# Two passes over a 5120 x 5120 adjacency matrix: halved first loads, two e sets built by ScalarE and Pool, and an eighth turn in two halves

## The chip, the core and the metric

The kernel runs on one core of a Trainium2 chip. The metric is the device time of one launch in microseconds. TensorE (PE, with PEld for its weight loads), VectorE (DVE), ScalarE (ACT), GpSimd (POOL) and SyncE (SP, which here issues only transfers) each take their instructions in order and wait for one another through semaphores.

## The reference, cut to what matters

```
h = maximum(layernorm(x), 0)                     # x: 5120 x 64
u = par_u[0]*par_u[1] * (diag_u[:,None]*h[:2048] @ W_u) + h[:2048]
i = par_i[0]*par_i[1] * (diag_i[:,None]*h[2048:] @ W_i) + h[2048:]
e = concatenate([u, i])                          # 5120 x 64
z = adj @ (adj.T @ e)                            # adj: 5120 x 5120 float32
out = layernorm(z)*gamma + beta + h
result = x + out
```

## The kernel before, in words

adj is read once, in 10 panels of 512 columns. A panel is 40 tiles of 128 rows and comes in 10 groups of 4 tiles, one load of 1 MB a group, issued by SP (`load`, L217). Two panels fit in `nat`, so a load of panel k+2 waits until TensorE has finished with panel k. `order(k)` gives the order of the groups: 2 to 9 and then 0 and 1 for the first three panels. "First" to "tenth" below count groups of panel 0 in that order; the eleventh and twelfth groups are the first two of panel 1.

For each panel TensorE first **gathers** (L618): it sums `adj.T @ e` over the groups into `acc1`, eight matmuls a group (each is two entries in the trace). DVE then **turns** each gathered group in place by 32x32 blocks (`turn`, L445, one instruction a group). When a panel's ten groups are gathered, DVE turns the sum (`turn_g`, L452) into `g_turn`, and ACT (L346) and POOL (L265) spread it into `g_rep` with eight copies each. Then TensorE **scatters**: `main_step` (L627) for 32 of the 40 tiles, `lo_step` (L633) for the other 8. The first `main_step` of panel 0 needs eight turned groups and the first four copies of either engine; step 8 needs all. TensorE's list is written out by hand, so that gathers of panel 1 stand between scatter steps of panel 0.

Before the first gather, e must be built. Its 40 tiles come in six sets (`PRE`, of 4, 4, 8, 8, 8, 8 tiles). The steps of a set are: DVE's statistics (`pre_stats`), ACT's root (`pre_sd`), DVE's reciprocal and bias (`pre_scale`), ACT's relu, one instruction a tile (`pre_relu`, L318), TensorE's transposes (`pre_transpose`, L593), ACT's copy of them to SBUF (`pre_copy`, L326), TensorE's products with the weights (`pre_weights`, L606), and DVE's `e = coef * product + h`, one instruction a tile (`pre_e`, L437). The two pairs of banks for the products are used in turn, so `pre_weights` of set g waits for the e of set g-2. `coef` comes from `diag` by four small transposes (`pre_coef`, L584). From set 3 on, transposes and products stand between half gathers. `keep_clock` (L685) is a matmul on a constant tile whose result nobody reads; it fills TensorE's waits at the start, `WARM` of them ahead of everything. `ones` and the transposed sets (`hT1`) lie where the last-loaded group of panel 1 will come, so this load waits for e to be complete.

## Time and profile before

| | |
|---|---|
| three runs, us | 388.89, 390.3, 390.53 (median 390.3) |
| the profiled execution: its own time, its span | 390.05 us, 387.9 us |
| PE busy | 376.1 us, 97% of the span |
| DVE busy | 263.3 us, 68% |
| ACT, POOL busy | 58.6 us (15%), 50.8 us (13%) |
| DMA | 108.43 MB, mean 280 GB/s |
| mean granted clock of TensorE | 0.993 of full |

The profiled execution's own time is 2.15 us more than its span (what lies around the program), and 0.25 us under the median. Busy time of an engine is the sum of its instructions' intervals without their overlap. The interval of a matmul reaches into the next one, so the distance between starts is what one costs.

### The profile page before, as it was taken

The numbers are of one execution on the slowest core, as the hardware profiler recorded it, in microseconds if no ns is written. First come the engines' busy times: TensorE is split into PE (matmuls) and PEld (weight loads), VectorE is DVE, ScalarE is ACT, GpSimd is POOL, SyncE is SP. The second block draws the span as 40 slices with busy tenths as digits, with TensorE's granted clock in tenths as the row PEclk, the third lists the DMA queues.
The fourth block names the chain that finished last, engine by engine and source line by source line (L and its number), as shares of the span: only waits on it lengthen the run. The fifth ranks groups of instructions, "written<-read, shape, count | busy, mean of one in ns | idle before, by whom it ended". The sixth has DMA issues, their size and how long they took to land.

```text
span 387.9 us, 12629 instructions
## 1 busy us (share of the span) xinstructions
PE 376.1 (97%) x5904; PEld 225.0 (58%) x5904; DVE 263.3 (68%) x295; ACT 58.6 (15%) x157; POOL 50.8 (13%) x107
## 2 busy tenths in 40 slices
PE   8899999999999999999999999999999999999992
PEld 6566556556645645564565556456645655565881
DVE  5899997505972991597099439906970993498276
ACT  4870300300030030003002000300030030003122
POOL 3000301790030030003002000300030030003001
PEclk9999999999999999999999999999999999999997
DMA  8999994499949957991998499489919975970012
GB/s 276 387 387 387 387 387 115 142 388 387 376 141 390 386 187 272 387 387 51 385 387 308 152 388 387 162 307 386 380 55 393 386 270 197 387 286 3 3 51 90
DMA packets 55787, 108.43 MB, mean 280 GB/s; under 512 B 1870, under 2 KB 4494, under 8 KB 55736
## 3 DMA queue, kind: packets, MB, share of 16 engines
q1 hardware_dynamic: 55232, 107.22, 75.8%
q8 instruction: 46, 0.75, 0.8%
q0 software_dynamic: 192, 0.13, 0.3%
q10 hardware_dynamic: 312, 0.28, 0.2%
q14 instruction: 5, 0.04, 0.0%
HBM read 106.32 MB, written 1.31 MB: 277 GB/s over the span
## 4 chain that ended last, share of the span: by engine, by line
PE 86%; DMA 5%; ACT 4%; SPq 3%; DVE 1%; issue 1%
PE bank L618 39%; PE bank L627 31%; PE bank L633 8%; DMA nat<-in_adj 4%; PE bank L752 4%; ACT h_sb L318 3%; SPq L217 3%; DMA x_sb<-in_x 1%; PE bank L593 1%; PE bank L795 1%; PE bank L785 1%; PE bank L685 0%; PE bank L606 0%; DVE nat L548 0%; DVE st L406 0%
## 5 line engine op out<-in xcount | busy, mean ns | idle before, releaser
L445 DVE STREAM_TRANSPOSE nat<-nat 128x2048 f32<-128x2048 f32 x100 | 221.8, 2276 | 103.0 <-PE bank L618 103.0
L618 PE MATMUL bank<-nat,e_sb 128*64 128x256 f32 x1600 | 177.2, 380 | 0.2 <-DMA nat<-in_adj 0.2
L618 PEld LDWEIGHTS bank<-nat,e_sb 128*64 128x64 f32 x1600 | 113.0, 137 | 64.4 <-issue 8.4
L627 PE MATMUL bank<-nat,g_rep 32*64 32x512 f32 x2304 | 140.7, 590 | 0.0
L627 PEld LDWEIGHTS bank<-nat,g_rep 32*64 32x64 f32 x2304 | 52.5, 131 | 49.2 <-issue 45.2
L346 ACT COPY g_rep<-g_turn 32x256 f32<-32x256 f32 x80 | 32.2, 402 | 294.1 <-DVE g_turn L452 292.4
L265 POOL COPY g_rep<-g_turn 32x256 f32<-32x256 f32 x80 | 31.7, 396 | 281.0 <-DVE g_turn L452 274.7
L633 PE MATMUL bank<-nat,g_rep 32*64 32x256 f32 x1280 | 47.3, 374 | 0.2 <-issue 0.2
L633 PEld LDWEIGHTS bank<-nat,g_rep 32*64 32x64 f32 x1280 | 29.5, 132 | 29.0 <-issue 27.0
L752 PE MATMUL bank<-nat,g_rep 32*64 32x256 f32 x512 | 14.3, 375 | 0.0
L318 ACT ACTIVATE h_sb<-x_sb,nb,rs 128x64 f32<-128x64 f32 x40 | 13.9, 430 | 0.0
L752 PEld LDWEIGHTS bank<-nat,g_rep 32*64 32x64 f32 x512 | 12.0, 131 | 1.7
L685 PE MATMUL bank<-nat 128*128 128x256 f32 x24 | 8.8, 534 | 1.2 <-DVE nat L456 1.2
L437 DVE SCALAR_TENSOR_TENSOR e_sb<-bank,coef,h_sb 128x64 f32<-128x64 f32 x40 | 8.2, 273 | 0.5 <-PE bank L606 0.3
L406 DVE BATCH_NORM_STATS2 st<-x_sb 128x6 f32<-128x64 f32 x40 | 5.6, 208 | 3.2 <-DMA x_sb<-in_x 3.2
L685 PEld LDWEIGHTS bank<-nat 128*128 128x128 f32 x24 | 6.3, 274 | 2.4 <-DVE nat L456 1.2
L288 POOL TENSOR_TENSOR x_sb<-x_sb,h_sb 128x512 f32<-128x512 f32 x5 | 6.4, 1279 | 1.2 <-DVE nat L445 1.2
L290 POOL TENSOR_TENSOR x_sb<-x_sb,bet 128x512 f32<-128x512 f32 x5 | 6.4, 1278 | 0.4
L606 PEld LDWEIGHTS bank<-wts,nat 64*128 64x128 f32 x80 | 4.9, 187 | 2.3 <-issue 1.9
L593 PE MATMUL bank<-ident,h_sb 128*128 128x128 f32 x20 | 3.5, 288 | 2.4 <-ACT h_sb L318 2.4
L606 PE MATMUL bank<-wts,nat 64*128 64x64 f32 x80 | 5.8, 279 | 0.0
L452 DVE STREAM_TRANSPOSE g_turn<-bank 128x256 f32<-128x256 f32 x10 | 4.5, 450 | 1.5 <-PE bank L618 1.1
(52 smaller groups left out, 59.5 us busy)
## 6 DMA issues: line engine op xcount, KB each, us to landing
nat<-in_adj SPq DMA_DIRECT2D x100, 1024.0 KB, 14.3
result<-nat SPq DMA_DIRECT2D x4, 256.0 KB, 2.5
x_sb<-in_x SPq DMA_DIRECT2D x3, 256.0 KB, 5.1
x_sb<-in_x SPq DMA_DIRECT2D x1, 512.0 KB, 4.8
result<-nat ACTq DMA_DIRECT2D x1, 256.0 KB, 2.2
wts<-in_L_gnn_W_u POOLq DMA_DIRECT2D x2, 16.0 KB, 4.4
wts<-in_L_gnn_W_i POOLq DMA_DIRECT2D x2, 16.0 KB, 4.7
gam<-in_L_gnn_ln_gamma POOLq DMA_DIRECT2D x1, 32.0 KB, 2.9
```

The lines of the kernel that those rows point to most:

```text
L217: sp.dma_start(dst, src.rearrange("(p u) j -> p u j", u=SUB)).then_inc(loaded[k % 2][g], 16)
L265: nc.gpsimd.tensor_copy(g_rep[quad(q), k % 2, OCT * c:OCT * (c + 1), Q:d], g_turn[quad(2 * c + 1), :].rearrange("p (s i) -> p s i", i=Q)). ...
L318: i = nc.scalar.activation(h_sb[:, t, :], x_sb[:, t, :], ACT.Relu, bias=nb1[:, t:t + 1], scale=rs1[:, t:t + 1])
L346: nc.scalar.copy(g_rep[quad(q), k % 2, OCT * c:OCT * (c + 1), 0:Q], g_turn[quad(2 * c), :].rearrange("p (s i) -> p s i", i=Q)).then_inc(gA ...
L437: i = nc.vector.scalar_tensor_tensor(out=e_sb[:, at, :], in0=e_ps[g % 2][t % 2][:, t // 2, :], scalar=coef[:, at % SUB, at // SUB:at // SU ...
L445: nc.vector.transpose(a, a).then_inc(turned, 1)
L606: i = nc.tensor.matmul(e_ps[g % 2][c][:, t // 2, :], hT1[half(c), g % 2, t // 2, :], wts[half(c), side, :], start=(t < 2), stop=True, skip ...
L618: i = nc.tensor.matmul(acc1[k % 2][half(c), :], e_sb[:, t, :], nat[:, k % 2, t, WH * c:WH * (c + 1)], start=(k < 2 and t == GROUP * order( ...
L627: return nc.tensor.matmul(h_main[q][half(c), :], g_rep[quad(q), k % 2, i, :], a, start=(k == 0 and i == 0), stop=False, tile_position=(Q * ...
L633: return nc.tensor.matmul(h_lo[q][half(c), :], g_rep[quad(q), k % 2, i, :], a, start=(k == 0 and i < 2), stop=(k == last and i >= BLOCKS - 2),
L685: nc.tensor.matmul(bank[3][:, WH:W], ones[:, 0:P], ones, start=True, stop=True)
L752: return nc.tensor.matmul(h_main[q][half(c), PART * Q * part:PART * Q * (part + 1)], g_rep[quad(q), last % 2, i, :], nat[quad(q), last % 2 ...
```

## The change

Five things are changed, all in the part before panel 1 is gathered.

- The loads of panel 0's ten groups and of panel 1's first are each two loads of 512 KB (two of the four tiles each) with a semaphore each; `gather` waits for the half that it is about to read. All other loads stay as they were.
- e of sets 5 and 6 is no longer DVE's. ACT copies the product from PSUM to `e_sb` (`pre_hw`, two copies a set), and POOL multiplies by `coef` and adds h, with two instructions of 512 elements a set. `coef` is laid out by tile for this.
- DVE's list is reordered: both 4-tile sets first, the statistics of sets 5 and 6 together, one turn ahead of e of set 4 and then six turns in a row; the eighth turn is two instructions of half size, with `turn_g` between them.
- TensorE's list is reordered: nine `keep_clock` ahead of all, then the `coef` transposes; the products of sets 1 and 2 stand together, after both transposes; the first group is gathered whole before the transposes of set 3; and later halves stand one or two places earlier among transposes and products.
- Only one group of panel 1 is gathered before the first `main_step`; the second moves behind the eighth step.

```
-WARM = 7
+WARM = 9
+            def load_halves(k, g):
+                src = adj[GROUP * P * g:GROUP * P * (g + 1), W * k:W * (k + 1)].rearrange("(p u) j -> p u j", u=SUB)
+                for part, landed in ((0, half_in), (1, loaded)):
+                    u = GROUP // 2 * part
+                    sp.dma_start(nat[:, k % 2, GROUP * g + u:GROUP * g + u + GROUP // 2, :],
+                                 src[:, u:u + GROUP // 2, :]).then_inc(landed[k % 2][g], 16)
...
             for g in order(0):
-                load(0, g)
-            for g in order(1):
+                load_halves(0, g)
+            load_halves(1, order(1)[0])
+            for g in order(1)[1:]:
                 if g == order(1)[-1]:
-                    sp.wait_ge(e_ok, n_pre)
+                    sp.wait_ge(eP_ok, n_pre - E_DVE)
                 load(1, g)
...
+            def pre_e(g):
+                t, size = PRE[g]
+                rows = e_sb[:, t:t + size, :]
+                pool.wait_ge(coef_ok, 1)
+                pool.wait_ge(hwc_ok, 2 * (g - E_DVE + 1))
+                nc.gpsimd.tensor_tensor(rows, rows, coef[:, t:t + size].unsqueeze(2).broadcast_to([P, size, d]),
+                                        ALU.mult).then_inc(eP_step, 1)
+                pool.wait_ge(eP_step, g - E_DVE + 1)
+                pool.wait_ge(h_ok, g + 1)
+                nc.gpsimd.tensor_tensor(rows, rows, h_sb[:, t:t + size, :], ALU.add).then_inc(eP_ok, 1)
...
+            def pre_hw(g):
+                t, size = PRE[g]
+                act.wait_ge(hw_done, g + 1)
+                for c in range(2):
+                    nc.scalar.copy(e_sb[:, t + c:t + size:2, :], e_ps[g % 2][c][:, 0:size // 2, :]).then_inc(hwc_ok, 1)
...
+            pre_copy(3)
+            pre_relu(4)
+            pre_copy(4)
+            pre_relu(5)
+            pre_hw(4)
+            pre_copy(5)
+            pre_hw(5)
...
             first = order(0)
             turn(0, first[0])
             pre_e(3)
-            turn(0, first[1])
-            pre_e(4)
-            for g in first[2:4]:
+            pre_scale(5)
+            for g in first[1:7]:
                 turn(0, g)
-            pre_e(5)
-            for g in first[4:7]:
-                turn(0, g)
+            turn_part(0, first[7], 0)
             turn_g(0)
-            for g in first[7:]:
+            turn_part(0, first[7], 1)
+            for g in first[8:]:
                 turn(0, g)
```

On TensorE, where the sets are built, the rows of its list before are these. L593 are transposes, L606 products with the weights, L618 gathers (four a half), and in brackets stands what the row waits for. The piece runs from the products of set 2 to the first half of the second group.

```order
L606 MATMUL bank<-wts,nat 128x64 [waits hT1_ok]
L606 MATMUL bank<-wts,nat 128x64 x3
L618 MATMUL bank<-nat,e_sb 64x256 [waits loaded0_2,e_ok]
L618 MATMUL bank<-nat,e_sb 64x256 x3
L593 MATMUL bank<-ident,h_sb 128x128 [waits hT1_ok,h_ok]
L593 MATMUL bank<-ident,h_sb 128x128 x3
L618 MATMUL bank<-nat,e_sb 64x256 [waits loaded0_2]
L618 MATMUL bank<-nat,e_sb 64x256 x3
L606 MATMUL bank<-wts,nat 128x64 [waits hT1_ok,e_ok]
L606 MATMUL bank<-wts,nat 128x64 x7
L618 MATMUL bank<-nat,e_sb 64x256 [waits loaded0_3,e_ok]
L618 MATMUL bank<-nat,e_sb 64x256 x3
```

In the changed kernel the same place reads as follows (its lines are L647 transposes, L660 products, L678 gathers, L745 `keep_clock`).

```order
L660 MATMUL bank<-wts,nat 128x64 [waits hT1_ok]
L660 MATMUL bank<-wts,nat 128x64 x3
L745 MATMUL bank<-nat 128x256 x2
L678 MATMUL bank<-nat,e_sb 64x256 [waits half_in0_2,eV_ok]
L678 MATMUL bank<-nat,e_sb 64x256 x3
L678 MATMUL bank<-nat,e_sb 64x256 [waits loaded0_2]
L678 MATMUL bank<-nat,e_sb 64x256 x3
L647 MATMUL bank<-ident,h_sb 128x128 [waits hT1_ok,h_ok]
L647 MATMUL bank<-ident,h_sb 128x128 x3
L678 MATMUL bank<-nat,e_sb 64x256 [waits half_in0_3,eV_ok]
L678 MATMUL bank<-nat,e_sb 64x256 x3
L660 MATMUL bank<-wts,nat 128x64 [waits hT1_ok,eV_ok]
```

Two `keep_clock` now stand ahead of the first gather, and both halves of the first group stand ahead of the transposes of set 3.

On TensorE, at the end of panel 0's gathers, the last rows of its list before the first `main_step` (L627) are these in the kernel before.

```order
L618 MATMUL bank<-nat,e_sb 64x256 [waits loaded0_1]
L618 MATMUL bank<-nat,e_sb 64x256 x7
L618 MATMUL bank<-nat,e_sb 64x256 [waits loaded1_2]
L618 MATMUL bank<-nat,e_sb 64x256 x7
L618 MATMUL bank<-nat,e_sb 64x256 [waits loaded1_3]
L618 MATMUL bank<-nat,e_sb 64x256 x7
L627 MATMUL bank<-nat,g_rep 64x512 [waits gP_ok,gA_ok,turned]
L627 MATMUL bank<-nat,g_rep 64x512 x63
```

In the changed kernel (L687 is `main_step`) they are:

```order
L678 MATMUL bank<-nat,e_sb 64x256 [waits loaded0_1]
L678 MATMUL bank<-nat,e_sb 64x256 x3
L678 MATMUL bank<-nat,e_sb 64x256 [waits half_in1_2]
L678 MATMUL bank<-nat,e_sb 64x256 x3
L678 MATMUL bank<-nat,e_sb 64x256 [waits loaded1_2]
L678 MATMUL bank<-nat,e_sb 64x256 x3
L687 MATMUL bank<-nat,g_rep 64x512 [waits gP_ok,gA_ok,turned]
L687 MATMUL bank<-nat,g_rep 64x512 x63
```

One group of panel 1 stands between the last gather of panel 0 and the first `main_step`, where two stood.

## Rows read from the trace of the kernel before

**Rows 1.** The page: busy time, share of the span, instructions

```profile
PE 376.1 (97%) x5904; PEld 225.0 (58%) x5904; DVE 263.3 (68%) x295; ACT 58.6 (15%) x157; POOL 50.8 (13%) x107
```

**Rows 2.** Stretches: length, PE, PEld, DVE, ACT, POOL busy, clock, DMA share, GB/s

```profile
12.84:29.51 16.67, 14.89 (x146) 9.43 (x144) 16.12 (x69) 12.71 (x37) 0.00 (x0) 1.00 1.05 387
29.51:43.48 13.97, 13.97 (x131) 9.11 (x129) 13.59 (x17) 2.71 (x7) 2.37 (x7) 1.00 1.05 387
```

**Rows 3.** Waits of SP's queue: total us, times, longest

```profile
SPq L217 <- PE bank L627: 130.5, 8, 21.5
```

**Rows 4.** TensorE in order of time, start to 13 us: start, length, what

```profile
1.17 6.32 PE L685 MATMUL bank<-nat 128*128 128x256 f32 x14 [1.17 <-DVE nat L456]
8.11 0.41 PE L593 MATMUL bank<-ident,h_sb 128*128 128x128 f32 x2 [0.62 <-ACT h_sb L318]
8.36 1.89 PE L685 MATMUL bank<-nat 128*128 128x256 f32 x8
10.18 0.66 PE L606 MATMUL bank<-wts,nat 64*128 64x64 f32 x8
10.77 0.64 PE L584 MATMUL bank<-ident,diag 10*128 10x10 f32 x4
...
12.84 1.08 PE L618 MATMUL bank<-nat,e_sb 128*64 128x256 f32 x8
```

**Rows 5.** TensorE in order of time, sets 3 to 5

```profile
14.90 0.66 PE L593 MATMUL bank<-ident,h_sb 128*128 128x128 f32 x4 [0.98 <-ACT h_sb L318]
15.49 1.08 PE L618 MATMUL bank<-nat,e_sb 128*64 128x256 f32 x8
16.50 1.11 PE L606 MATMUL bank<-wts,nat 64*128 64x64 f32 x16
17.54 1.08 PE L618 MATMUL bank<-nat,e_sb 128*64 128x256 f32 x8
18.89 0.66 PE L593 MATMUL bank<-ident,h_sb 128*128 128x128 f32 x4 [0.27 <-ACT h_sb L318]
...
21.53 1.08 PE L618 MATMUL bank<-nat,e_sb 128*64 128x256 f32 x8
22.88 0.66 PE L593 MATMUL bank<-ident,h_sb 128*128 128x128 f32 x4 [0.27 <-ACT h_sb L318]
```

**Rows 6.** TensorE, the first eight main steps of panel 0

```profile
43.48 7.12 PE L627 MATMUL bank<-nat,g_rep 32*64 32x512 f32 x128
```

**Rows 7.** DVE in order of time, set 6 to the turned sum

```profile
31.70 1.58 DVE L437 SCALAR_TENSOR_TENSOR e_sb<-bank,coef,h_sb 128x64 f32<-128x64 f32 x8
33.20 6.68 DVE L445 STREAM_TRANSPOSE nat<-nat 128x2048 f32<-128x2048 f32 x3
40.14 0.45 DVE L452 STREAM_TRANSPOSE g_turn<-bank 128x256 f32<-128x256 f32 x1 [0.25 <-PE bank L618]
```

**Rows 8.** ACT and POOL in order of time: panel 0's spreading copies

```profile
40.62 3.38 ACT L346 COPY g_rep<-g_turn 32x256 f32<-32x256 f32 x8 [12.47 <-DVE g_turn L452]
...
40.74 3.59 POOL L265 COPY g_rep<-g_turn 32x256 f32<-32x256 f32 x8 [35.61 <-DVE g_turn L452]
```

**Rows 9.** POOL in order of time: its 512-element operations

```profile
73.78 1.27 POOL L288 TENSOR_TENSOR x_sb<-x_sb,h_sb 128x512 f32<-128x512 f32 x1 [1.23 <-DVE nat L445]
75.13 1.28 POOL L290 TENSOR_TENSOR x_sb<-x_sb,bet 128x512 f32<-128x512 f32 x1
```

**Rows 10.** Issues of the tenth and eleventh groups' loads: start, length

```profile
20.80 2.86 SPq L217 DMA_DIRECT2D nat<-in_adj  x1
...
23.71 2.56 SPq L217 DMA_DIRECT2D nat<-in_adj  x1
```

**Rows 11.** The same two loads, in that order: count, size, us to landing

```profile
nat<-in_adj SPq DMA_DIRECT2D x1, 1024.0 KB, 14.8
...
nat<-in_adj SPq DMA_DIRECT2D x1, 1024.0 KB, 14.4
```

More of the change, by code:

```diff
@@ L85, in gnn_kernel @@
         diag = sb("diag", [groups, GROUP * P])
-        coef = sb("coef", [P, SUB, groups])
+        coef = sb("coef", [P, tiles])
         par = sb("par", [groups, 2])
@@ L131, in gnn_kernel @@
         loaded = [[sem(f"loaded{b}_{g}") for g in range(groups)] for b in range(2)]
+        half_in = [[sem(f"half_in{b}_{g}") for g in range(groups)] for b in range(2)]
         ones_ok = sem("ones_ok")
@@ L331, in _ @@
             pre_relu(0)
-            for g in range(2, n_pre):
-                pre_sd(g)
-                pre_copy(g - 2)
-                pre_relu(g - 1)
-            pre_copy(n_pre - 2)
-            pre_relu(n_pre - 1)
-            pre_copy(n_pre - 1)
+            pre_relu(1)
+            pre_sd(2)
+            pre_copy(0)
+            pre_copy(1)
+            pre_sd(3)
+            pre_relu(2)
+            pre_copy(2)
+            pre_relu(3)
+            pre_sd(4)
+            pre_sd(5)
+            pre_copy(3)
[5 more added lines that the diff above has]
+            pre_hw(5)
             def spread_g(k):
@@ L445, in turn, with turn_part @@
                 nc.vector.transpose(a, a).then_inc(turned, 1)
+            def turn_part(k, g, part):
+                if part == 0:
+                    dve.wait_ge(p1_done, groups * k + order(k).index(g) + 1)
+                t = GROUP * g + GROUP // 2 * part
+                a = nat[:, k % 2, t:t + GROUP // 2, :].rearrange("p t j -> p (t j)")
+                i = nc.vector.transpose(a, a)
+                if part:
+                    i.then_inc(turned, 1)
             def turn_g(k):
@@ L460, in _ @@
             pre_diag()
+            pre_scale(1)
             pre_stats(2)
-            pre_scale(1)
             pre_stats(3)
@@ L612, in gather @@
                 first_t, size = (0, GROUP) if part is None else (part * GROUP // 2, GROUP // 2)
-                pe.wait_ge(loaded[k % 2][g], 16 * (k // 2 + 1))
+                apart = k == 0 or k == 1 and g == order(1)[0]
+                if part != 1 and apart:
+                    pe.wait_ge(half_in[k % 2][g], 16)
+                if part == 1 or not apart:
+                    pe.wait_ge(loaded[k % 2][g], 16 * (k // 2 + 1))
                 if k >= 2 and g == order(k)[0]:
@@ L616, in gather @@
                 for t in range(GROUP * g + first_t, GROUP * g + first_t + size):
+                    if part is None and apart and t == GROUP * g + GROUP // 2:
+                        pe.wait_ge(loaded[k % 2][g], 16)
                     for c in range(2):
@@ L684, in keep_clock @@
                 for _ in range(times):
-                    nc.tensor.matmul(bank[3][:, WH:W], ones[:, 0:P], ones, start=True, stop=True)
+                    nc.tensor.matmul(bank[6][:, WH:W], ones[:, 0:P], ones, start=True, stop=True)
             pe.wait_ge(ones_ok, 1)
```

65 lines of the change are left out of this document (37 added, 28 removed).

## The prediction

> **What bounds the kernel now.** I read the page first, then the table of stretches, then each engine in order of time around the change, and last the loads. TensorE is busy for 376.1 of 387.9 us [rows 1], so a change of order can win only what TensorE stands idle. From 29.51 to the first main step it has no idle time at all, and in the stretch in which e is built it is busy 14.89 of 16.67 us [rows 2]: 1.78 us idle. Ahead of that lie the start (1.17 us) and 0.62 us of waiting [rows 4]. SP's loads of later panels wait for TensorE's scatter steps [rows 3], so they move with TensorE: what the head of the program wins or loses is carried to the end unchanged. I therefore follow one quantity, the time at which the first main step of panel 0 can start (43.48 now, [rows 6]), corrected for the gather that is moved behind it.
>
> The unit prices: 16 half gathers (the fifth to the twelfth group) fill 13.97 us [rows 2], so a half costs 0.87. In [rows 5] four transposes cost 15.49 - 14.90 = 0.59, a half gather ahead of products 16.50 - 15.49 = 1.01, and the products of an 8-tile set 17.54 - 16.50 = 1.04. The small ones in [rows 4]: two transposes 0.25, a `keep_clock` (two entries) (10.18 - 8.36)/4 = 0.45, the products of a 4-tile set 0.59, the `coef` transposes about 0.6.
>
> **The change part by part.** *The start, up to the transposes of set 3.* The seven warming matmuls take 6.32 us, 0.90 each, and the later ones 0.45: the clock rises from its lower to its upper level somewhere around their end [rows 4]. The two added ones start at 7.3 (the 14 entries end at 7.49, the last one's tail of about 0.2 included) and take 0.9 us in all at the upper clock, so TensorE is free at 8.2. Then in order: `coef` 0.6, one filler 0.45, two transposes 0.25, two fillers 0.9, two transposes 0.25, one filler 0.45, two sets of products 1.2, two fillers 0.9: 5.0 us, so the first gather is at 13.2 against 12.84. A step of the kind that is spaced by itself costs about 0.1 less than my 0.45 (eight entries are 1.89 long with their tail), a change of kind about 0.1 more; these bound the start between 12.9 and 13.8. Then come two half gathers (1.74), where one stood, and the transposes of set 3 at 14.95, with 14.7 to 15.5 as bounds. Before, they waited for h of set 3 until 14.90. I take 15.15, between the middle of the bounds and the sum, since every gap in [rows 4] between kinds of work was positive: **0.25 us late**. ACT's loop then runs as before. It is what spaces the transposes by 3.99 us (14.90, 18.89, 22.88, each ended by ACT's relu [rows 5]), and ACT cannot copy set 3 before its transposes are done. So set 4's transposes come at 19.14 instead of 18.89; TensorE's own work in between (0.59 + 1.01 + 1.04 = 2.64) is no bound.
>
> *From there to the main steps.* Before, TensorE did 0.59 + 1.01 + 1.04 + 0.87 = 3.51 us in each 3.99 us loop and was idle 0.48; this shows as 21.53 + 0.87 = 22.40, then 22.88. It happens twice more (sets 5 and 6): 0.96 us. Now three half gathers stand in the loop instead of two, so it takes 4.38 us, more than ACT needs, and the idle time is gone: **0.96 us won**. From set 4's transposes to the first main step there were 43.48 - 18.89 = 24.59 us with 21 half gathers; now there are 19, so 24.59 - 1.74 - 0.96 = 21.89, and TensorE is ready for the main step at 19.14 + 21.89 = 41.03. The work that had to be done by then is 1.74 less, so the time to compare with is 43.48 - 1.74 = 41.74.
>
> *The wait that takes its place.* The last gather of panel 0 ended at 43.48 - 4 x 0.87 = 40.00. The turned sum began at 40.14 [rows 7], POOL's copies at 40.74, and its fourth was done at 40.74 + 4 x 3.59/8 = 42.54; ACT's at 40.62 + 4 x 3.38/8 = 42.31 [rows 8]. So main steps can start 2.54 us after the last gather. Two groups (3.49 us) covered this before; one group (1.74 us) does not. It is now bare: **0.80 us lost**. The last gather of panel 0 ends at 41.03 - 1.74 = 39.29, the main step starts at 41.83, that is 0.09 us later than 41.74.
>
> *What must not be late for this.* DVE: e of set 4 can start when its products end, 19.14 + 0.59 + 0.87 + 1.01 + 1.04 = 22.65. It takes 1.50 (33.20 - 31.70), its neighbour `pre_scale` some 0.35 (an estimate), six turns 6 x 2.23 = 13.4 and the half turn 1.1 [rows 7]: free at 39.0, and the sum is asked of it at 39.4. It has 0.4 us to spare; without the two sets taken from DVE (3 us) it would be 2.6 us late, which is what that part of the change is worth here: cover, no gain of its own. The second half turn (1.1) ends before the copies. ACT: its two more copies a set (0.42 each by [rows 8]) lie behind the last relu, where nothing is waited for but set 6's transposes: those start at 27.9, and ACT is free by 28.3, ahead of their end at 28.5. POOL: an operation took 1.27 or 1.28 [rows 9], a set 2.65 with the wait between. Set 5: relu of set 6 done 27.5, copies 28.3, e ready 31.0, wanted by the seventh group at 32.3. Set 6: products done 30.5, copies 31.4, e ready 34.05, wanted at 35.8. 1.3 and 1.75 us to spare.
>
> *The halved loads.* The tenth group landed at 20.80 + 14.8 = 35.6 and the eleventh at 23.71 + 14.4 = 38.1 [rows 10, 11]; their last halves are wanted at 38.4 and 40.15. Whole groups would be in time too, by 2.8 and 2.0 us, so the half semaphores win nothing. What they cost is between nothing and SP's and the queue's time for 11 more transfers; it is felt only beyond 2.0/11 = 0.18 us each. I take nothing: a load was issued every 2.9 us and 14.8 us in flight, so what one transfer pays by itself lies under its neighbours [rows 10, 11].
>
> The Trainium skill, page "DMA: Bandwidth & Descriptors", section "Bandwidth", speaks against the halving: it asks for transfers of 1 MiB or more, and its section "Anatomy of one DMA" gives about 2.0 us of fixed cost to each. By that, paid in series, 11 more transfers would put the eleventh group 22 us later; the rows show landings 2.5 us apart, so the trace does not bear the serial reading out.
>
> *Sum.* -0.96 + 0.25 + 0.80 = +0.09 us on the profiled execution's 390.05, which is 0.25 under the median of the runs shown: **390.1 us**, no change. Behind the main step nothing is added or removed; the moved gather costs the same 1.74 there.
>
> **The rivals.** (a) *POOL's e is late* (the other side by name: slower). The operations of [rows 9] ran with no turn beside them, while here DVE turns throughout. If each took twice as long, set 5 would be ready at 28.3 + 5.3 = 33.6, 1.3 us late, and set 6 at 38.9 against 35.8 + 1.3 = 37.1, 1.8 us more: 393.2 us. It decides from about 0.65 us more an operation. Against it: POOL's copies ran beside turns without a visible change in their spacing (0.45 [rows 8]). The Trainium skill, "SBUF — State Buffer", section "Who interferes with whom", has the two engines block one another only where DVE has two SBUF inputs or a two-port mode; a turn has one input, so by that rule (a) does not happen, and the sum stays. 0.05. (b) *The clock rises later*, so the added fillers run at 0.90 and some small steps too: set 3 about 0.9 us later, 391.0. For it: the rise lies at most a few tenths before the end of the seventh; against: the clock column reads 1.00 in the stretches [rows 2], and all after 8.11 is fast. 0.12. (c) *The halves cost the queue*: at 0.5 us each the eleventh group lands 5.5 us later, 3.5 us past its need, 393.6. 0.03. (d) *The copies are quicker to start and the start has no gaps*: set 3 on time or early and 0.3 us less bare wait, 389.3 us. 0.15. More cannot be won, since only 1.78 us is idle behind 12.84, of which 1.1 is the wait for set 3 that stays. My forecast: 0.65.
>
> **How the numbers follow.** 0.5% of this kernel is 1.95 us, about what a measurement can tell from no change. The forecast, (b) and (d) all lie within it. What is left is the scatter of runs (388.89 to 390.53): it puts the result under 388.35 at 0.06. Slower takes (a), (c) and a little scatter: 0.08. Same: 0.86. The range takes in (b) and (d) and the scatter: 388.8 to 391.4.
>
> **What would show it.** TensorE: the first gather at 12.9 to 13.8; no idle between the transposes of set 4 and the last gather; 0.5 to 1.1 us of idle before the first main step, ended by POOL's copies; the first main step within 0.5 us of 41.8. DVE waits 0.1 to 0.5 us ahead of the turned sum. ACT waits over 1 us for the transposes of set 3. POOL's four operations at 1.3 us. No wait of TensorE for a load. The prediction is wrong if the main step comes before 41, or if TensorE waits for POOL's e or a load.

## The result, and the profile after

The changed kernel took **392.59 us** (median of 7 executions, 391.30 to 393.13); the kernel before took 390.50 us on the same chip (7 executions, 388.89 to 391.35). The ratio is 1.0053, with an interval of 1.0034 to 1.0071: slower by about 2.1 us. The forecast of 390.1 us missed, and the result lies above its range of 388.8 to 391.4. Timed once more on another chip (`after_third`), the ratio was 1.0040 (1.0017 to 1.0063).

The page after, busy time and the two costliest TensorE lines (L678 gathers, L687 main steps), and the queue q8 that carries TensorE's instructions; the first row answers to [rows 1].

```profile
PE 376.7 (96%) x5910; PEld 228.0 (58%) x5910; DVE 260.1 (67%) x280; ACT 59.7 (15%) x161; POOL 55.2 (14%) x111
...
q8 instruction: 46, 0.75, 0.8%
...
L678 PE MATMUL bank<-nat,e_sb 128*64 128x256 f32 x1600 | 177.3, 380 | 0.2 <-DMA nat<-in_adj 0.2
...
L687 PE MATMUL bank<-nat,g_rep 32*64 32x512 f32 x2304 | 141.1, 589 | 2.5 <-issue 1.7
```

PE's busy time is almost unchanged, so the time went into gaps. TensorE in order of time, from the start to panel 0's first main step (it answers to [rows 4 to 6]):

```profile
1.17 6.58 PE L745 MATMUL bank<-nat 128*128 128x256 f32 x18 [1.17 <-DVE nat L513]
...
11.66 1.13 PE L745 MATMUL bank<-nat 128*128 128x256 f32 x4
12.72 1.95 PE L678 MATMUL bank<-nat,e_sb 128*64 128x256 f32 x16
14.60 0.66 PE L647 MATMUL bank<-ident,h_sb 128*128 128x128 f32 x4
...
18.59 0.65 PE L647 MATMUL bank<-ident,h_sb 128*128 128x128 f32 x4 [1.28 <-ACT h_sb L348]
19.18 1.95 PE L678 MATMUL bank<-nat,e_sb 128*64 128x256 f32 x16
...
22.09 1.08 PE L678 MATMUL bank<-nat,e_sb 128*64 128x256 f32 x8
23.11 0.65 PE L647 MATMUL bank<-ident,h_sb 128*128 128x128 f32 x4
...
30.26 10.58 PE L678 MATMUL bank<-nat,e_sb 128*64 128x256 f32 x96
41.65 7.13 PE L687 MATMUL bank<-nat,g_rep 32*64 32x512 f32 x128 [0.81 <-POOL g_rep L281]
```

The main step is at 41.65 where 41.83 was forecast, behind a bare wait of 0.81 us that POOL's copies end. Nothing in these 42 us is 2 us late. The other engines were in time too (DVE, ACT and POOL in order of time, beside [rows 7 to 9]; in brackets the idle time before and what ended it):

```profile
39.16 0.45 DVE L509 STREAM_TRANSPOSE g_turn<-bank 128x256 f32<-128x256 f32 x1 [0.61 <-PE bank L678]
```

```profile
15.30 0.58 ACT L356 COPY nat<-bank 128x512 f32<-128x512 f32 x1 [1.78 <-PE bank L647]
```

```profile
27.74 1.04 POOL L290 TENSOR_TENSOR e_sb<-e_sb,coef 128x512 f32<-128x512 f32 x1 [22.62 <-ACT e_sb L363]
28.86 1.27 POOL L294 TENSOR_TENSOR e_sb<-e_sb,h_sb 128x512 f32<-128x512 f32 x1
```

Next I looked for the first place at which the two traces part by 2 us. Panel 0's first narrow scatter matmul (`lo_step`) starts at 71.75 before and at 71.66 after:

```profile
71.75 1.50 PE L633 MATMUL bank<-nat,g_rep 32*64 32x256 f32 x48
```

```profile
71.66 1.72 PE L693 MATMUL bank<-nat,g_rep 32*64 32x256 f32 x56
```

The gathers of panel 2, the next work behind that scatter, start at 89.19 before and at 91.28 after. Before, TensorE ran through; after, it stood still twice. The gather's row of before, then all rows of after from 78 to 92 us with idle time, and the gather:

```profile
89.19 3.67 PE L618 MATMUL bank<-nat,e_sb 128*64 128x256 f32 x32
```

```profile
82.15 0.64 PE L687 MATMUL bank<-nat,g_rep 32*64 32x512 f32 x2 [0.83 <-issue]
...
88.56 2.79 PE L687 MATMUL bank<-nat,g_rep 32*64 32x512 f32 x36 [0.87 <-issue]
91.28 1.95 PE L678 MATMUL bank<-nat,e_sb 128*64 128x256 f32 x16
```

"Issue" means that no semaphore was waited for; that the instruction itself was not there is shown by the queue below. PEld (the weight loads) shows the same two places:

```profile
82.15 0.19 PEld L687 LDWEIGHTS bank<-nat,g_rep 32*64 32x64 f32 x2 [1.71 <-issue]
88.56 0.23 PEld L687 LDWEIGHTS bank<-nat,g_rep 32*64 32x64 f32 x15 [1.49 <-issue]
```

Two stretches of 2 us, before and then after (length, PE and PEld busy, DVE, ACT, POOL, clock, DMA share, GB/s); the clock is full in both, so it is not the cause:

```profile
80.00:82.00 2.00, 2.00 (x64) 1.35 (x56) 0.00 (x0) 0.00 (x0) 1.92 (x3) 1.00 1.05 396
88.00:90.00 2.00, 2.00 (x30) 0.83 (x17) 0.00 (x0) 0.00 (x0) 0.00 (x0) 1.00 1.06 388
```

```profile
80.00:82.00 2.00, 1.32 (x36) 0.37 (x17) 0.00 (x0) 0.00 (x0) 1.92 (x3) 1.00 1.02 371
88.00:90.00 2.00, 1.45 (x32) 0.86 (x33) 0.00 (x0) 0.00 (x0) 0.00 (x0) 1.00 1.04 384
```

What is late there can be read from the queues. The page has 46 transfers of 0.75 MB in all on the queue q8, which are 16 KB each, for 2 x 5910 = 11,820 instructions of TensorE, which are 257 a transfer. From one stall to the next (82.14 to 88.50) the trace has 127 weight loads, 127 matmuls and 2 semaphore instructions: 256 entries. I call the place between two such blocks of 256 a border. The transfer that the first stall waited for (queues of after, 79.8 to 81.2 us) came while the panel's loads filled the DMA engines:

```profile
q1 hardware_dynamic: 255, 0.51, 101.6%
q8 instruction: 1, 0.02, 4.0%
```

By the records of that queue it began at 79.86, which is 4.3 us after TensorE had passed the border of the block before it. Before, the same transfer began 2.9 us after its border (78.60), and the trace prints no idle time there. A transfer takes 0.9 to 1.1 us here, and the first instruction of its block starts another 1.2 to 1.6 us later, at both borders of all 18 traces of this document. So a block that TensorE works off in 5.0 to 5.8 us leaves little room for a transfer that begins 3 us late.

### The profile page after: what moved, and what is told of

Its sections match the earlier page's. It is cut to its first block, busy times and chain, and to the rows that moved or that the text cites. A ratio compares the mean times of both kernels' runs of the same rounds, so it can differ in the third digit from the quotient of the medians.

```text
span 390.5 us, 12647 instructions
## 1 busy us (share of the span) xinstructions
PE 376.7 (96%) x5910; PEld 228.0 (58%) x5910; DVE 260.1 (67%) x280; ACT 59.7 (15%) x161; POOL 55.2 (14%) x111
## 4 chain that ended last, share of the span: by engine, by line
PE 82%; DMA 7%; SPq 6%; ACT 1%; issue 1%; DVE 1%; POOL 0%; POOLq 0%
PE bank L678 36%; PE bank L687 29%; DMA nat<-in_adj 7%; PE bank L693 7%; SPq L225 6%; PE bank L814 4%; PE bank L745 2%; PE bank L660 1%; PE bank L647 1%; ACT h_sb L348 1%; PE bank L857 1%; PE bank L847 1%; POOL g_rep L281 0%; DVE nat L602 0%; PE bank L840 0%
## 5 line engine op out<-in xcount | busy, mean ns | idle before, releaser
L492 DVE STREAM_TRANSPOSE nat<-nat 128x2048 f32<-128x2048 f32 x99 | 219.3, 2275 | 107.2 <-PE bank L678 107.2
L678 PE MATMUL bank<-nat,e_sb 128*64 128x256 f32 x1600 | 177.3, 380 | 0.2 <-DMA nat<-in_adj 0.2
L678 PEld LDWEIGHTS bank<-nat,e_sb 128*64 128x64 f32 x1600 | 112.9, 137 | 65.4 <-issue 8.4
L687 PE MATMUL bank<-nat,g_rep 32*64 32x512 f32 x2304 | 141.1, 589 | 2.5 <-issue 1.7
L687 PEld LDWEIGHTS bank<-nat,g_rep 32*64 32x64 f32 x2304 | 54.4, 131 | 50.3 <-issue 45.0
L693 PE MATMUL bank<-nat,g_rep 32*64 32x256 f32 x1280 | 50.6, 375 | 0.8 <-issue 0.8
L693 PEld LDWEIGHTS bank<-nat,g_rep 32*64 32x64 f32 x1280 | 31.6, 132 | 28.8 <-issue 26.3
L814 PE MATMUL bank<-nat,g_rep 32*64 32x256 f32 x512 | 14.3, 375 | 0.0
L814 PEld LDWEIGHTS bank<-nat,g_rep 32*64 32x64 f32 x512 | 11.9, 131 | 1.7
L745 PE MATMUL bank<-nat 128*128 128x256 f32 x30 | 10.0, 487 | 1.2 <-DVE nat L513 1.2
L745 PEld LDWEIGHTS bank<-nat 128*128 128x128 f32 x30 | 7.0, 249 | 2.5 <-DVE nat L513 1.2
L484 DVE SCALAR_TENSOR_TENSOR e_sb<-bank,coef,h_sb 128x64 f32<-128x64 f32 x24 | 5.0, 276 | 2.2 <-PE bank L660 2.1
L660 PEld LDWEIGHTS bank<-wts,nat 64*128 64x128 f32 x80 | 4.9, 187 | 1.9 <-issue 1.9
L660 PE MATMUL bank<-wts,nat 64*128 64x64 f32 x80 | 5.5, 278 | 0.0
L290 POOL TENSOR_TENSOR e_sb<-e_sb,coef 128x512 f32<-128x512 f32 x2 | 2.1, 1043 | 23.7 <-ACT e_sb L363 23.7
```

The costliest lines, as they stand in the source:

```text
L492: nc.vector.transpose(a, a).then_inc(turned, 1)
L660: i = nc.tensor.matmul(e_ps[g % 2][c][:, t // 2, :], hT1[half(c), g % 2, t // 2, :], wts[half(c), side, :], start=(t < 2), stop=True, skip ...
L678: i = nc.tensor.matmul(acc1[k % 2][half(c), :], e_sb[:, t, :], nat[:, k % 2, t, WH * c:WH * (c + 1)], start=(k < 2 and t == GROUP * order( ...
L687: return nc.tensor.matmul(h_main[q][half(c), :], g_rep[quad(q), k % 2, i, :], a, start=(k == 0 and i == 0), stop=False, tile_position=(Q * ...
L693: return nc.tensor.matmul(h_lo[q][half(c), :], g_rep[quad(q), k % 2, i, :], a, start=(k == 0 and i < 2), stop=(k == last and i >= BLOCKS - 2),
L745: nc.tensor.matmul(bank[6][:, WH:W], ones[:, 0:P], ones, start=True, stop=True)
```

## The experiments

There were sixteen runs behind the first pair, in four groups. Each was timed against the kernel before on the same chip, the groups on different chips; timed ones have 12 executions, beside 29 to 35 of the kernel before. The table holds what the traces show, in us: x is the start of DVE's first statistics (when the input has landed), G0 the first gather, M0 panel 0's first main step, L0 the first narrow scatter matmul, G2 the first gather of panel 2.

```
kernel            x     G0     M0     L0     G2     G2-L0  ratio (interval)
before            4.32  12.84  43.48  71.75  89.19  17.44
before_again      4.04  12.57  43.20  71.47  89.19  17.72  one execution
three_in_flight   3.98  12.51  43.14  71.41  88.66  17.25  0.9985 (0.9966-1.0003)
halves_only       3.72  12.24  42.87  71.14  89.67  18.53  0.9985 (0.9966-1.0003)
halves_twice      3.66  12.18  42.81  71.08  88.94  17.86  0.9996 (0.9975-1.0017)
code_shift        3.60  12.12  42.90  71.17  89.93  18.76  1.0013 (0.9991-1.0034)
after             3.73  12.72  41.65  71.66  91.28  19.62  1.0053 (1.0034-1.0071)
after_again       3.61  13.30  42.24  72.24  91.30  19.06  one execution
after_third       3.62  12.74  41.69  71.69  90.41  18.72  1.0040 (1.0017-1.0063)
after_hold        3.57  13.09  42.03  72.04  90.84  18.80  1.0015 (0.9993-1.0036)
whole_loads       3.64  12.71  41.65  71.65  90.12  18.47  1.0028 (1.0001-1.0054)
less_code         3.58  12.06  40.99  71.00  89.85  18.85  1.0028 (1.0004-1.0052)
less_code_whole   3.77  13.21  42.14  72.14  89.81  17.67  1.0014 (0.9995-1.0034)
less_code_hold    4.28  12.57  41.51  71.51  89.17  17.66  1.0014 (0.9991-1.0037)
fewer_fillers     3.58  11.93  42.56  72.56  90.43  17.87  0.9994 (0.9972-1.0017)
best_parts        3.59  11.96  42.76  71.03  89.02  17.99  0.9994 (0.9975-1.0014)
best_hold         3.53  12.22  42.92  71.19  89.30  18.11  0.9985 (0.9964-1.0007)
best_hold_two     3.62  11.79  41.88  70.15  88.59  18.44  0.9970 (0.9948-0.9991)
```

The stretch G2 - L0 can be cut at TensorE's two borders in it, which lie behind the same entry (1985th and 2241st record of the trace) in all 18 traces. "To 1" is L0 to the first entry of the block ahead of the first border. "Block 1" is from there to the first entry of the next, "block 2" from there to the first entry behind the second border, and "rest" from there to G2. "Late" is how long after the first entry of block 1 the transfer that brings block 2 began. All in us.

```
kernel            late   to 1   block 1  block 2  rest
before            2.92   3.93   5.34     6.27     1.90
before_again      2.97   3.93   5.58     6.31     1.90
three_in_flight   2.79   3.93   5.42     6.00     1.90
halves_only       4.01   3.93   6.39     6.31     1.90
halves_twice      3.15   3.93   5.72     6.31     1.89
code_shift        3.51   3.89   5.74     6.41     2.72
after             4.31   3.89   6.60     6.41     2.72
after_again       3.75   3.89   6.04     6.41     2.72
after_third       3.30   3.89   5.70     6.41     2.72
after_hold        3.66   3.89   6.06     6.13     2.72
whole_loads       2.99   3.89   5.45     6.41     2.72
less_code         4.08   3.93   6.72     6.31     1.90
less_code_whole   2.97   3.94   5.54     6.29     1.90
less_code_hold    2.97   3.93   5.54     6.29     1.90
fewer_fillers     3.24   3.93   5.74     6.31     1.90
best_parts        4.08   3.93   6.40     5.76     1.90
best_hold         3.63   3.94   5.97     6.31     1.90
best_hold_two     3.97   3.93   6.30     6.31     1.90
```

Two things make up the loss. Block 2 ends late in the old kernel too: it lasts 5.8 to 6.4 us in the 18 traces, and its own entries are started within 5.0 to 5.8 (the trace of `before_again` prints 0.17 us of this as idle on issue). With 12 more entries in the list, 12 more of the scatter's entries stand behind its border: the rest is 2.72 us instead of 1.90 in all six traces with the longer list and in no other. Block 1 lasts longer the later its transfer begins, 5.3 to 6.7 us. In the first pair the 2.18 us that G2 - L0 grew by are 1.26 in block 1, 0.14 in block 2 and 0.82 in the rest, less 0.04 ahead of them.

### First group: which part of the change opens the gaps

The theory: three fillers more than before are 12 entries more in TensorE's list (a filler is two matmuls with two loads), so every 256-entry border falls elsewhere in the scatter; and the halved loads queue more transfers ahead of an instruction transfer. The rival: the gaps are chance, or belong to the new order.

**after_again**, the changed kernel once more.

> The changed kernel once more, for a second trace. In the first trace the first main step of panel 0 came at 41.65 us as forecast, and up to 68.2 us TensorE was 0.09 us ahead of the kernel before; but the gathers of panel 2 began at 91.28 instead of 89.19 us, with two gaps of 1.4 us at 80.7 and 87.1 us for which no wait is shown, 256 entries of TensorE's list apart, each after a 16 KB transfer on the instruction queue. Theory F (the instruction transfer comes late): the same two gaps at the same entries, gathers of panel 2 at 91.3 within 0.3 us. Rival N (chance of one execution): the gaps are elsewhere or gone, and those gathers begin near 89.2.

391.82 us. G2 is again at 91.30, with the same second gap of 0.87 us at 88.58 and a first one of 0.27 us. So the stalls are no accident of one execution, though their size varies. But the head came out 0.6 us later than in the first trace: the warming fillers took 7.16 us instead of 6.58.

```profile
1.17 7.16 PE L745 MATMUL bank<-nat 128*128 128x256 f32 x18 [1.17 <-DVE nat L513]
```

**whole_loads**, the changed kernel with whole loads:

```
-                load_halves(0, g)
-            load_halves(1, order(1)[0])
-            for g in order(1)[1:]:
+                load(0, g)
+            for g in order(1):
```

> The changed kernel with whole 1 MB loads again (one semaphore a group); all else as in the changed kernel. Theory Q (the 11 extra transfers shift the phase of SP's queue, so that the burst of panel 2's loads stands in front of TensorE's instruction transfer for longer): the gap at 80.7 us goes, gathers of panel 2 begin near 89.1, ratio to the kernel before 0.999 to 1.001. Theory C (the head's order and its 12 more entries in TensorE's list place the 256-entry border where it hurts): the gaps stay, ratio 1.004 to 1.007. The head itself is the same by both: first main step at 41.5 to 41.9 us.

391.22 us (389.34 to 394.37), 1.0028, between what the two theories asked. Its trace has one stall, not two:

```profile
87.40 2.79 PE L686 MATMUL bank<-nat,g_rep 32*64 32x512 f32 x36 [0.87 <-issue]
```

**halves_only**, the kernel before with the halved loads and their waits alone (`load_halves` of the diff above, and nothing else).

> The kernel before with only the halved loads of panel 0 and of panel 1's first group, and the waits for halves. Theory Q: the head is unchanged (first main step at 43.5 us) and a gap of about 1 us appears near 81 us, ratio 1.003 to 1.006. Theory C: nothing changes, ratio 0.999 to 1.001.

389.71 us (388.54 to 391.27). The trace has two smaller stalls (0.26 and 0.47 us of idle), yet the median did not rise.

**code_shift**, the kernel before with three more fillers where TensorE waits anyway:

```
+            keep_clock(2, 7)
...
+            keep_clock(1, 7)
```

> The kernel before with three more filler matmuls (12 more entries in TensorE's list) in waits of its head, two ahead of the transposes of set 3 and one ahead of those of set 4, into a bank that nothing uses yet. The waits there are 0.98 and 0.48 us, the fillers 0.43 us each, so the first main step stays within 0.1 us of 43.5. Theory C: the shift of the list by 12 entries alone brings gaps near 81 and 87 us, ratio 1.003 to 1.007. Theory Q: ratio 0.999 to 1.001.

391.25 us (389.55 to 392.71), 1.0013, less than the theory asked. Twelve entries that cost little where they stand (M0 - x is 39.30 against 39.15 or 39.16 in the other old heads) bring the stall of 0.87 us into a kernel whose order is otherwise the old one:

```profile
87.21 2.79 PE L627 MATMUL bank<-nat,g_rep 32*64 32x512 f32 x36 [0.87 <-issue]
```

What follows: the traces show the mechanism, and a shift of the list alone calls it up. The timings of a single part (0.1 to 0.2%) are at the edge of what they can tell: the interval of `code_shift` includes 1.

### Second group: the list made as long as before

**before_again**, the kernel before, for a second trace of it.

> The kernel before once more, for a second trace. In its first trace x landed 0.6 us later (DVE's statistics at 4.32 us) than in all five later traces of its variants (3.6 to 3.7). Expected: statistics at 3.6 to 3.7, the first main step at 42.9 instead of 43.5, so that the changed kernel's 41.65 to 42.24 is to be compared with 42.9 - 1.74 = 41.2 and its head is 0.5 to 1.0 us slower, not 0.1 faster. Of TensorE's instruction transfers the one behind panel 2's first loads starts at 78.5 to 78.7, no gap over 0.3 us near 81 and 87 us.

390.4 us. The input landed at 4.04, later than I expected, and the whole head followed it: G0 - x is 8.52 or 8.53 in all the first six kernels of the table, whose head is the old one. This turned my attention to x, which landed 0.6 us late in the very trace that the prediction was made from.

**less_code**, the changed kernel with six of the nine warming fillers replaced by three of 512 columns (`keep_wide`, 12 entries fewer):

```
-            keep_clock(WARM)
+            keep_clock(3)
+            pe.wait_ge(ones_ok, 2)
+            keep_wide(3)
```

> The changed kernel with the same filling time in fewer entries: six of the nine fillers ahead of all are replaced by three of 512 columns, 12 entries of TensorE's list less, so that every later step stands at the same distance from a 256-entry border as in the kernel before. Theory C (the place of the border costs 1.0 us at 87 us): the gap at 87 us goes, the head stays as it is, ratio to the changed kernel's 392.6 about 0.9975 (391.6 us); a gap at 81 us stays (halved loads). Rival R (the two gaps are only the result of late instruction transfers, wherever the border is): both stay, 392.6.

391.65 us (388.74 to 394.9). The stall of 0.87 is gone and the rest is back at 1.90, but two stalls of 0.59 and 0.46 stand in its place: in this trace the transfer began 4.08 us late and block 1 took 6.72, so G2 - L0 hardly moved.

**less_code_whole**, the same with whole loads.

> The same with whole loads too. Theories C and Q together: no gap at 81 and none at 87 us; only the head's 0.5 to 1.0 us is left, 390.8 to 391.3 us. Rival R: 391.6 or more.

391.18 us (389.0 to 392.35). Between 70 and 93 us the trace lists no idle time of TensorE on issue, and G2 - L0 = 17.67 as before the change. What is left of the loss (1.0014) is the head's: with x at 3.77, M0 is at 42.14.

**three_in_flight**, the kernel before with at most three loads outstanding from panel 2 on, to ask whether the depth of the queue is what holds an instruction transfer back:

```
+                    at = order(k).index(g)
+                    if at >= 3:
+                        sp.wait_ge(loaded[k % 2][order(k)[at - 3]], 16 * (k // 2 + 1))
```

> The kernel before, but from panel 2 on SP issues a load only when the third before it has landed, so that at most three are in flight. If TensorE's instruction transfer is late because it stands behind the loads already queued (theory F), its delay behind the border it belongs to falls from 3 to 4 us to under 3, the small gaps of TensorE from 81 us on go, and the time falls by 1 to 2 us (388.5 to 389.5). If the delay comes from within the transfer engines and not from how much is queued, it stays at 3 to 4 us and the time is the same or, if loads now come late, up to 5 us longer.

390.15 us (388.37 to 390.69). The instruction transfers at the two borders still began 2.8 and 3.5 us late, where the old kernel's began 2.9 and 3.8. A shorter queue of loads is not a cure; why a transfer begins at once in some stretches (the one near 72 us) and 3 to 4 us late in others stays open.

### Third group: how steady it is, and the fillers

**after_third**, the changed kernel timed again.

> The changed kernel, timed beside the others of this job and traced a third time. So far the stretch from the first narrow scatter matmul of panel 0 to the gathers of panel 2 took 17.3 to 17.7 us in four traces with whole loads and the list as before, 18.5 and 18.9 in two with halved loads alone, 18.8 and 18.5 in two with 12 more entries alone, 19.6 and 19.1 in two with both. Expected here: 19.0 to 19.7, and 391.8 to 392.8 us in the median. If the 2 x 2 pattern was chance, under 18.5.

392.24 us (389.93 to 393.81). Only one stall in this trace, 0.87 at 87.69; G2 - L0 18.72.

**halves_twice**, `halves_only` timed again.

> The kernel before with halved first loads alone, once more: its first timing was 0.15% under the kernel before, while its trace showed a gap that the kernel before does not have. Theory Q: the stretch takes 18.4 to 18.9 us again and TensorE's instruction transfer at panel 2's first loads starts about 4.0 us behind its border instead of 3.0; ratio 1.000 to 1.003. Rival (halving costs nothing in most executions): 17.3 to 17.8 us and a ratio of 0.998 to 1.000.

390.3 us (388.9 to 391.62), G2 - L0 17.86, the transfer 3.15 us behind its border where `halves_only` had 4.0. Twice timed, halved loads in the old kernel cost nothing that the medians can tell (0.9985 and 0.9996): of the two, the rival fits better.

**fewer_fillers**, `less_code_whole` with the plain fillers again, but seven ahead of all and one (not two) ahead of the first gather:

```
-WARM = 9
+WARM = 7
...
-            keep_clock(2)
+            keep_clock(1)
```

> The changed kernel with whole loads and three fillers fewer (seven ahead of all, one ahead of the first gather), which also takes the 12 entries out of the list. Theory H (the added fillers make the head follow the rise of the clock instead of the landing of x): transposes of set 3 at 13.9 to 14.4 us instead of 14.6 to 15.2, the first main step at 41.0 to 41.4, the stretch of panel 1's scatter at 17.3 to 17.7 us, the time at the kernel before's (ratio 0.998 to 1.000). Rival (the fillers are needed to hold the clock): slow matmuls of 0.63 us after 8 us and a ratio over 1.002.

389.87 us (388.7 to 392.47), 0.9994. G0 is at 11.93, ended by a wait of 0.28 us for e, so this head has no spare filler. In the trace, though, the clock fell. TensorE in order of time, and the stretches from 17 us (PE, PEld, DVE, ACT, POOL busy, then the granted clock):

```profile
17.79 0.66 PE L646 MATMUL bank<-ident,h_sb 128*128 128x128 f32 x4 [1.28 <-ACT h_sb L347]
18.38 3.63 PE L677 MATMUL bank<-nat,e_sb 128*64 128x256 f32 x16
```

```profile
17.00:18.00 1.00, 0.21 (x2) 0.21 (x3) 1.00 (x6) 1.00 (x5) 0.00 (x0) 1.00 1.05 385
18.00:19.00 1.00, 1.00 (x8) 0.64 (x8) 0.97 (x5) 0.64 (x3) 0.00 (x0) 0.73 1.06 389
19.00:20.00 1.00, 1.00 (x8) 0.51 (x6) 1.00 (x1) 1.00 (x5) 0.00 (x0) 0.50 1.07 387
...
22.00:23.00 1.00, 1.00 (x20) 0.93 (x18) 0.00 (x0) 0.00 (x0) 0.00 (x0) 1.00 1.05 387
```

Behind the 1.28 us in which TensorE waits for set 4's h, it ran at half clock (1.2 GHz) until 22 us; 16 matmuls took 3.63 us instead of 1.95, 1.7 us lost in all. The old kernel waited 0.27 us there [rows 5].

**best_parts**, `fewer_fillers` with both groups of panel 1 ahead of the first main step again, and the three loads in flight:

```
-            gather(1, order(1)[0])
+            for g in order(1)[0:2]:
+                gather(1, g)
```

> As fewer_fillers, with two groups of panel 1 ahead of the first main step again and at most three loads in flight from panel 2 on. The bare wait of 0.81 us ahead of the first main step goes (up to 0.4 us of waiting for the twelfth group's load may take its place), so the first main step comes at 41.9 to 42.4 us with one more group gathered, 0.6 to 1.1 us better than the kernel before: 388.7 to 389.7 us, ratio 0.996 to 0.999. Rival (the wait only moves, to DVE, which would be late with its turns): the first main step over 42.7 us, ratio 1.000.

389.99 us (388.85 to 391.34), 0.9994, above the 389.7 at most that I expected. POOL's copies are covered again, but the second whole group had not landed:

```profile
40.88 1.95 PE L680 MATMUL bank<-nat,e_sb 128*64 128x256 f32 x16 [0.76 <-DMA nat<-in_adj]
```

### Fourth group: a filler in the long wait

Theory: the bare wait of 1.28 us lets the clock fall in some executions, and one filler in it prevents that. Evidence ahead of it: a mean granted clock of 0.992 or less stood in 14 of 80 executions with the new order, and in none of those of the old one that have a clock on record. The sign is indirect. The clock is also at half in the last 1.7 to 5.1 us of every trace, and the kernel before has a mean of 0.993 by that alone, the same as `fewer_fillers` with its fall. Nor does it mark the slow executions: in the first seven of the changed kernel the five with a low mean took 391.30 to 393.13 us and the two others 392.39 and 392.59, so the 2.1 us are not explained by it. The rival: those means are scatter.

**after_hold**, the changed kernel with one 512-column filler in that wait (two warming fillers merged into one, so that the list keeps its length):

```
-            keep_clock(WARM)
+            keep_clock(7)
+            pe.wait_ge(ones_ok, 2)
+            keep_wide(1)
...
+            keep_wide(1, 7)
```

> The changed kernel with one filler of 512 columns (0.86 us) in TensorE's wait of 1.28 us ahead of set 4's transposes; two of the fillers ahead of all are merged into one, so that the list has as many entries as in the changed kernel. Theory K (that wait lets the clock fall in some executions): none of 12 executions at a granted clock of 0.992 or less where the changed kernel had 6 of 20; the median falls from 392.2-392.6 to 391.6-392.0 us; gaps at 81 and 87 us stay. Rival (the low clocks come from elsewhere, as from the start): 2 to 4 of 12 at 0.992 or less, median 392.2 or more.

391.52 us (389.71 to 392.82), 1.0015. The wait shrank to 0.23 us and the set came no later than with the wait.

```profile
17.61 1.12 PE L751 MATMUL bank<-nat 128*128 128x512 f32 x2
18.96 0.66 PE L649 MATMUL bank<-ident,h_sb 128*128 128x128 f32 x4 [0.23 <-ACT h_sb L349]
```

**less_code_hold**, `less_code_whole` with the same filler.

> less_code_whole with the same filler in that wait and as many entries as there. Theory K: none of 12 at 0.992 or less (2 of 12 there), 390.6 to 391.0 us instead of 391.2. Rival: one to four of 12, 391.2.

391.75 us (390.19 to 392.65), 1.0014: no gain over `less_code_whole` in the median.

**best_hold**, `best_parts` with the same filler.

> best_parts with the same filler in that wait. Its trace had the first main step at 42.76 us behind a wait of 0.76 us for the twelfth group's load. Theory K: none of 12 at 0.992 or less, 389.6 to 389.9 us against 390.0. The first main step stays at 42.7 to 42.9 us.

390.1 us (389.2 to 391.62), 0.9985, a little over what I expected. The wait for the second group is still 0.71 us.

**best_hold_two**, `best_hold` with halved loads for the first two groups of panel 1 alone:

```
-            for g in order(1):
+            load_halves(1, order(1)[0])
+            load_halves(1, order(1)[1])
+            for g in order(1)[2:]:
```

> best_hold with only the loads of panel 1's first two groups halved, and waits for halves there. The wait for the twelfth load falls from 0.76 us to 0.3 us or less, the first main step comes at 42.1 to 42.4 us. Two more transfers before panel 2, so a late instruction transfer near 81 us is possible. If it doesn't come: 389.0 to 389.5 us, ratio 0.996 to 0.998.

389.64 us (388.8 to 391.63), 0.9970 (0.9948 to 0.9991): 0.3% under the kernel before, the only one of these runs whose interval lies below it. It was not timed beside the changed kernel. The wait for the second group is gone; 112 matmuls run into the main step without a gap:

```profile
29.33 12.62 PE L684 MATMUL bank<-nat,e_sb 128*64 128x256 f32 x112
41.88 7.12 PE L693 MATMUL bank<-nat,g_rep 32*64 32x512 f32 x128
```

With the filler, none of 48 executions of four kernels had a mean clock of 0.992 or less. At the rate of 14 in 80 some eight were to be expected, which speaks against the rival. It isn't settled: all four kernels ran on one chip, on which none with the new order and without the filler was timed, and the share differed between timings (5 of 7 in the first timing, 3 of 36 in the third group). What this is worth in the median is less clear: `after_hold` is 0.25% under `after_third`, `best_hold` 0.1% under `best_parts`, and `less_code_hold` level with its partner.

## Why the prediction was wrong

**The step that failed** is "what the head of the program wins or loses is carried to the end unchanged", with "behind the main step nothing is added or removed; the moved gather costs the same 1.74 there". The gather does (L0 - M0 is 30.01 after and 28.27 before, 1.74 more), and from G2 to the end of the span the five traces of the two kernels took 298.4 to 299.2 us. But between L0 and G2, in a scatter that the change doesn't touch, the changed kernel's traces took 19.62, 19.06 and 18.72 us against 17.44 and 17.72: 1.55 us more in the mean. TensorE's instructions came late there, a cost that the prediction's sum has no term for. Where the borders lie is part of the program: three more fillers move each by 12 entries, which adds 0.82 us behind the second border in every trace that has them (`code_shift` 18.76, `whole_loads` 18.47, against 17.67 when the list has its old length with whole loads). The rest of the loss is block 1, whose transfer began 3.3 to 4.3 us late in the changed kernel's traces and 2.9 or 3.0 in the old one's. The halved loads alone gave 18.53 and 17.86 in their two traces, and 18.85 in `less_code`.

**"0.25 us late" for set 3** was mis-sized because its reference was the trace with the latest input of all. In the old head everything follows x: set 3's transposes start 10.58 us behind it (14.90 with x at 4.32 [rows 5]). In the other traces of the table x lies between 3.53 and 4.28, mostly near 3.65 (the old kernel's own second trace has 4.04), and a usual old head would have them at 14.24. The new head doesn't follow x; it follows the fillers. It had set 3 at 14.60 and, in `after_again`, at 15.18: 0.36 to 0.94 us late. Rival (b), a later rise of the clock, is what `after_again` shows against `after`: the nine fillers took 7.16 instead of 6.58 us. The clock records of the traces have the rise from half to full at 7.30 us there and at 6.13 in `after`, where the trace that the prediction went by has it at 7.34. So `after_again`, with set 3 at 15.18, is the case for which 15.15 was forecast, and `after` had an early rise. The first main step follows: with the rise at 5.76, 6.13, 6.80 and 7.30 it is at 41.51, 41.65, 42.03 and 42.24 (`less_code_hold`, `after`, `after_hold`, `after_again`), half a us for each us. The Trainium skill, page "TensorE: Matmul & The Clock Gate", section "What's actually happening", says that the point of the rise differs between runs of one kernel; the two traces agree.

**"0.96 us won" in the loop** was 0.59. I had worked the idle time out as 0.48 a loop, from a half of 0.87. A half ahead of transposes costs 1.02 (22.09 to 23.11, without a wait), and the rows of before said outright that the idle was 0.27 each time [rows 5]; the 1.78 us of [rows 2] are 0.98 and three times 0.27, too. Twice 0.27 is 0.54. The printed idle time was the better number.

**"0.80 us lost" in the bare wait** was right: 0.81 in the first trace, 0.8 in the others. The terms now close. With x at its usual place the old main step would stand at 42.81 (`halves_twice`), less the moved gather's 1.74 at 41.07; 41.07 + 0.36 - 0.59 + 0.81 = 41.65, which is the trace's. So the head costs 0.6 us in this trace, and not 0.09. The agreement of 41.65 with my 41.83 was luck: set 3 was 0.55 us earlier than forecast, because of the clock, and the loop won 0.37 less. `less_code_whole`, with the list at its old length and whole loads, has the head's cost alone, 1.0014 (0.9995 to 1.0034), that is 0.5 us, if it is any.

**"TensorE's own work in between is no bound"** was true and overlooked its price. I read 3.99 us of ACT's loop against 2.64 us of work, so the idle time of 1.3 us ahead of set 4 was foreseen, but not that TensorE's clock can fall behind it: 1.7 us in the one trace that caught it, with an indirect sign of it in 14 of 80 executions.

**Right were** the covers. POOL's e was never waited for, at 1.04 and 1.27 us an operation beside DVE's turns. Rival (a) falls, as the Trainium skill's page "SBUF — State Buffer", section "Who interferes with whom", would have it, and the trace agrees. DVE had 0.61 us to spare ahead of the sum, above the 0.1 to 0.5 that I gave; ACT waited 1.78 us for set 3. TensorE's waits for loads are 0.2 us in all, as before. The halved loads win nothing in the head, and rival (c), a queue that lands them too late, did not happen. The fixed cost of a transfer that the prediction took from the Trainium skill, page "DMA: Bandwidth & Descriptors", section "Anatomy of one DMA", stands there for transfers issued by GpSimd; these are SP's, and 11 more of them cost TensorE no wait. Where two groups of panel 1 are gathered ahead of the main step, halves do help: a wait of 0.71 us in `best_hold`, none in `best_hold_two`.

**In sum**, 0.6 us in the head against a usual x (1.2 with the later rise), and in the scatter 2.2 us in the first pair and 1.0 to 2.2 between any two traces, against 2.1 and 1.8 us in the two timings. Whether a clock that falls in some executions adds to the median isn't shown.

**What stays open.** The timings resolve 0.2%, and the parts are of that size: the medians put the head and the shift at some 0.15% each, the halved loads between -0.15% (`halves_only`) and 0.15% (`less_code` against `less_code_whole`). Whether the halved loads of the first 40 us can delay an instruction transfer at 79 us, or whether their traces merely drew the later ones, isn't settled: it began 3.15 to 4.3 us late in the eight traces with halved loads, 2.8 to 3.5 in eight with whole ones, but 4.1 and 3.6 in `best_parts` and `best_hold`, which have whole loads too. Nor is what makes a transfer begin late.

## What to carry to other kernels

The length of an engine's instruction list is a resource: where an engine runs short instructions densely beside a full DMA queue, even a few that cost next to nothing where they stand can leave more work behind a late block of instructions, so compare the idle time on "issue" far behind the edit, and not only at it. Before pricing a change of a kernel's head from one trace, compare that trace's input landing with others, and take idle time from the row that prints it. A wait that opens on TensorE should be priced with the clock that may fall behind it; one filler in it is cheap.

## What the runs showed of the hardware

- TensorE's instructions came in 46 transfers of 16 KB for 11,820 instructions. The two stalls lay one block of 256 entries apart, 0.83 and 0.87 us each, and are named "issue".
- In the same stretch, panel loads queued, such a transfer began 2.8 to 4.3 us after the start of the block before the one that it brought, took 0.9 to 1.1 us, and the first instruction of its block started 1.2 to 1.6 us after its end (18 traces).
- The clock rose from half to full between 4.03 us (`less_code`) and 7.34 us (`before`), and between 6.13 and 7.30 in three traces of one kernel.
- POOL's multiply with a broadcast operand took 1.04 us, its plain add of the same 512 elements 1.27.
- TensorE's clock was granted at half after a wait of 1.28 us in one trace, and in the other traces with the same wait at full: `less_code_whole` has the wait of 1.28 and then 16 matmuls in 1.95 us. The length of the wait alone does not decide it: `before_again` and `three_in_flight` wait 1.37 and 1.59 us near 7.8 us and stay at full.
